# Decoder layer on one core: the decay denominators move from the attention output to q, and a matmul with the identity replaces a VectorE sum

## The chip, the cores and the metric

The kernel runs on one core of one Trainium2 chip. The metric is device time in microseconds. The five engines have queues of their own: TensorE (PE, with its weight loads listed as PEld), VectorE (DVE), ScalarE (ACT), GpSimd (POOL) and SyncE (SP). Each runs its own instructions in program order and waits on semaphores that the others raise.

## The reference

One post-norm decoder layer on x of 2 x 512 tokens, width 128: linear attention with a causal running sum, cross attention to 77 context rows, and a mixture of eight experts plus a shared one. The change touches the first of the three:

```python
phi_q, phi_k = relu(q) + EPS, relu(k) + EPS          # 16 heads of 8
kv = einsum('bhnd,bhne->bhnde', phi_k, v)
S = cumsum(kv, axis=2)                               # over the 512 tokens
out = einsum('bhnd,bhnde->bhne', phi_q, S)
scale = (softplus(alpha_log) + 1e-6) * (softplus(beta_log) + 1e-6) * sqrt(8)   # one per head
denom = maximum(scale * pos, EPS)                    # pos = 1 .. 512
out = out / denom
x = layernorm(x + out @ proj_w.T)
```

The denominator depends on the token and the head alone, so it may be applied to q or to the output.

## The kernel before

The 1024 tokens are eight tiles of 128 tokens (t = 0 to 7). The program is a software pipeline written out by hand: each engine has a `step(i)` that lists its pieces in a fixed order, and `at(lag, piece)` runs a piece for tile i - lag. In step i the linear attention works on tile i, the cross attention on tile i - 1, and the experts on tiles i - 2 and i - 3. Steps -6 to 2 also hold the preparation of the weights. There is no scheduler: the order in the lists is the order of each queue.

For one tile the linear attention goes like this. `qkv` (PE) makes q, k into bank aM and v into bank aS. `phi_qk` (DVE, L1069) writes phi = relu + EPS for q and k. `outer` (POOL, L405, two halves) makes the products of k with v; ACT rounds them (L552), POOL takes the rest (`outer_rest`, L410), and `prefix` (PE) sums both over the tokens with a triangular matrix into aS. `weighted_prefix` (DVE, L1078, two halves) multiplies by q, `sum_d` (DVE, L1084) sums over d into o_in. Beside this, `turn_q` (PE) transposes q (L773) and makes the tile's k-transposed-v product, `keep_q` (ACT, L559) copies both to qTs, and `earlier_tiles` (PE) multiplies q by the state of the tiles before. `add_earlier` (DVE, L1090) adds this to o_in, `over_denominator` (DVE, L1094) multiplies by the reciprocal denominators inv_den, `turn_o` (PE, L797) transposes the result, `keep_o` (ACT, L563) copies it, and `proj` (PE) projects it. `norm1` (DVE) and `rsqrt1` (POOL, L427 to L432) follow.

POOL's step begins with the two halves of `outer`, then `rsqrt2` (L451, L453) of tile i - 2, which gives `scale_x2` (DVE, L1146) its factor, and with it `turn_x2` (PE, L856). Line L696 is the helper through which all plain matmuls go.

Of the kernel before, what the change touches and what calls it, by code (L numbers as in the profile page):

```python
# [24 lines left out]
ALU = mybir.AluOpType  # L25
# [3 lines left out]
P = 128  # L29
B, T, D = 2, 512, 128  # L30
# [3 lines left out]
H, HD = 16, 8  # L34
# [24 lines left out]
def nth(t, k=0, n=1):  # L59

    return n * t + (k + 1)


def wait_before(eng, signal, t, n=1):

    if t > 0:
        eng.wait_ge(signal, n * t)


def is_first(t):  # L70
    return t == 0


def turns(i):


    def at(lag, piece, *args):
        t = i - lag
        if 0 <= t < TILES:
            piece(t, *args)  # L80

    def once(step, piece, *args):
        if i == step:
            piece(*args)
    return at, once
# [9 lines left out]
def decoder_layer(nc, x, xT, first, ctx, decay, k, q, wv, wo, wup, wdown, out):  # L95
    with ExitStack() as stack:
        def sb(name, shape, dt=F32):
            return stack.enter_context(nc.sbuf_tensor(name, shape, dt))

        def bank(name):  # L100
            return stack.enter_context(nc.psum_tensor(name, [P, BANK], F32))

        def sem(name):
            return stack.enter_context(nc.semaphore(name))
# [18 lines left out]
        ident = sb("ident", [P, P])  # L123
# [11 lines left out]
        inv_den = sb("inv_den", [P, TILES, H])  # L135
# [16 lines left out]

        xTt = sb("xTt", [D, P])
        phi = sb("phi", [P, 2 * D])
        o_sum = sb("o_sum", [P, D])
        v = sb("v", [P, D])
        kv = sb("kv", [P, H, HD, HD])
        kv_high = sb("kv_high", [P, 2, BANK], F32R)
# [1 line left out]
        qTs = sb("qTs", [P, 2 * P])  # L160
        state = sb("state", [D, D])
        state_t = sb("state_t", [D, D])
        qS = sb("qS", [P, H, HD, HD])
        o_in = sb("o_in", [P, D])
        o = sb("o", [P, D])
        oT = sb("oT", [D, P])
        r1 = sb("r1", [P, D])
        stat1 = sb("stat1", [P, 6])
# [51 lines left out]
        aS, aM, b0, b1 = bank("aS"), bank("aM"), bank("b0"), bank("b1")  # L220
# [18 lines left out]
            sem("above_link"), sem("choose_link"), sem("pool_prep"), sem("state_link"))  # L239
        var1_link, var2_link, var3_link = sem("var1_link"), sem("var2_link"), sem("var3_link")  # L240

        qkv_done, phi_ready, o_sum_ready, v_ready = sem("qkv_done"), sem("phi_ready"), sem("o_sum_ready"), sem("v_ready")
        kv_ready, kv_high_ready, kv_low_ready = sem("kv_ready"), sem("kv_high_ready"), sem("kv_low_ready")
        qT_done, qT_ready, inter_done, state_ready = sem("qT_done"), sem("qT_ready"), sem("inter_done"), sem("state_ready")
        S_done, qS_ready, o_in_ready, o_ready = sem("S_done"), sem("qS_ready"), sem("o_in_ready"), sem("o_ready")
        oT_done, oT_ready, proj_done, r1_ready = sem("oT_done"), sem("oT_ready"), sem("proj_done"), sem("r1_ready")
        var1_ready, rstd1_ready, z_ready, x1_ready = (
            sem("var1_ready"), sem("rstd1_ready"), sem("z_ready"), sem("x1_ready"))
# [57 lines left out]
        def halves(j):  # L306

            return slice(j * H // 2, (j + 1) * H // 2)
# [34 lines left out]
        def _(pool):  # L343
# [50 lines left out]
                                   ALU.subtract).then_inc(wup_low_ready, 1)  # L394


            def outer(t, j):

                if j == 0:
                    pool.wait_ge(phi_ready, nth(t))  # L400
                    pool.wait_ge(v_ready, nth(t))
                n = [P, H // 2, HD, HD]
                k_ = phi[:, D:].rearrange("p (h d) -> p h d", d=HD)[:, halves(j), :].unsqueeze(2).to_broadcast(n)
                v_ = v[:, :].rearrange("p (h e) -> p h e", e=HD)[:, halves(j), :].unsqueeze(3).to_broadcast(n)
                pool.tensor_tensor(kv[:, halves(j), :, :], k_, v_, ALU.mult).then_inc(kv_ready, 1)  # L405
# [69 lines left out]
            def step(i):  # L475
                at, once = turns(i)
                at(0, outer, 0)
                at(0, outer, 1)
                at(2, rsqrt2)
                at(1, xn_rest)  # L480
                at(0, outer_rest, 0)
                at(2, x2_rest)
                once(1, wup_rest, 4)
                at(2, experts_above)
                once(-2, rsqrt_context)
                at(0, outer_rest, 1)
                once(0, wup_rest, 0)
                once(0, wup_rest, 1)
                once(2, wup_rest, 6)
                once(2, wup_rest, 7)  # L490
                once(0, wup_rest, 2)
                once(-3, first_constants)
                once(1, wup_rest, 5)
                at(1, normalise, 0)
                at(1, normalise, 1)
                at(1, normalise, 2)
                once(-1, more_constants)
                at(0, update_state)
                at(3, rsqrt3)
                once(2, wup_rest, 8)  # L500
                once(0, wup_rest, 3)
                at(0, rsqrt1)

            steps(step, -3, 3)

        @block.scalar
        def _(act):
# [52 lines left out]

            def keep_o(t):
                act.wait_ge(oT_done, nth(t))
                act.copy(oT[:, :], aS[:, 0:P]).then_inc(oT_ready, 1)  # L563


            def xn_full(t):
# [127 lines left out]
        def _(pe):  # L694
            def mm(ps, lhsT, rhs, start=True, stop=True):
                return pe.matmul(ps, lhsT, rhs, start=start, stop=stop)  # L696
# [73 lines left out]
            def turn_q(t):  # L770

                pe.wait_ge(phi_ready, nth(t))
                pe.transpose(aM[:, 0:P], phi[:, 0:D], ident[:, :])  # L773
                pe.wait_ge(v_ready, nth(t))
                mm(aM[:, P:2 * P], phi[:, D:], v[:, :]).then_inc(qT_done, 1)

            def earlier_tiles(t):

                if is_first(t):
                    pe.wait_ge(pool_const, 3)  # L780
                pe.wait_ge(qT_ready, nth(t))
                wait_before(pe, state_ready, t)
                mm(aM[:, 2 * P:3 * P], qTs[:, 0:P], state[:, :]).then_inc(inter_done, 1)

            def prefix(t, j):

# [6 lines left out]
                mm(aS[:, :], causal_r[:, :], kv_low[:, j, :], start=False).then_inc(S_done, 1)  # L793

            def turn_o(t):
                pe.wait_ge(o_ready, nth(t))
                pe.transpose(aS[:, 0:P], o[:, :], ident[:, :]).then_inc(oT_done, 1)  # L797

            def proj(t):
                if is_first(t):  # L800
# [175 lines left out]
        def _(dve):  # L976
# [11 lines left out]
            link = linked(dve_prep)  # L988
# [23 lines left out]
            def decay_scale():  # L1012
                link(dve.tensor_scalar(sp_p[:, :], sp_p[:, :], SOFTPLUS_EPS, None, ALU.add))
                link(dve.tensor_tensor(sp_w[:, 0:H], sp_p[:, 0:H], sp_p[:, H:], ALU.mult))
                link(dve.tensor_scalar(sp_w[:, 0:H], sp_w[:, 0:H], float(HD) ** 0.5, None, ALU.mult))
                dve.wait_ge(pool_const, 2)
                n = [P, TILES, H]
                link(dve.tensor_tensor(inv_den[:, :, :], sp_w[:, 0:H].unsqueeze(1).to_broadcast(n),
                                       pos[:, :].unsqueeze(2).to_broadcast(n), ALU.mult))
                link(dve.tensor_scalar(inv_den[:, :, :], inv_den[:, :, :], DEN_EPS, None, ALU.max))  # L1020
                link(dve.reciprocal(inv_den[:, :, :], inv_den[:, :, :]))

            def context_stats():
                dve.wait_ge(ld["ctx"], 16)
# [40 lines left out]


            def phi_qk(t):
                dve.wait_ge(qkv_done, nth(t))
                dve.tensor_scalar(phi[:, :], aM[:, 0:2 * D], 0.0, PHI_EPS, ALU.max, ALU.add).then_inc(phi_ready, 1)  # L1069

            def weighted_prefix(t, j):

                if j == 0:
                    dve.wait_ge(phi_ready, nth(t))
                dve.wait_ge(S_done, nth(t, j, 2))
                q_ = phi[:, 0:D].rearrange("p (h d) -> p h d", d=HD)[:, halves(j), :].unsqueeze(2).to_broadcast(
                    [P, H // 2, HD, HD])
                dve.tensor_tensor(qS[:, halves(j), :, :], q_, aS[:, :].rearrange("p (h e d) -> p h e d", d=HD, e=HD),  # L1078
                                  ALU.mult).then_inc(qS_ready, 1)

            def sum_d(t):
# [1 line left out]
                dve.wait_ge(qS_ready, nth(t, 1, 2))  # L1083
                dve.tensor_reduce(o_in[:, :].rearrange("p (h e) -> p h e", e=HD),  # L1084
                                  qS[:, :, :, :], X, ALU.add).then_inc(o_in_ready, 1)

            def add_earlier(t):
                dve.wait_ge(inter_done, nth(t))
                dve.wait_ge(o_in_ready, nth(t))
                dve.tensor_tensor(o_sum[:, :], o_in[:, :], aM[:, 2 * P:3 * P], ALU.add).then_inc(o_sum_ready, 1)  # L1090

            def over_denominator(t):
                dve.wait_ge(o_sum_ready, nth(t))
                dve.tensor_tensor(o[:, :].rearrange("p (h d) -> p h d", d=HD),  # L1094
                                  o_sum[:, :].rearrange("p (h d) -> p h d", d=HD),
                                  inv_den[:, bass.ds(t, 1), :].rearrange("p a h -> p (a h)").unsqueeze(2)
                                  .to_broadcast([P, H, HD]), ALU.mult).then_inc(o_ready, 1)

            def norm1(t):

# [102 lines left out]
            def step(i):  # L1203
                at, once = turns(i)
                at(0, phi_qk)
                at(3, hidden, 4)
                at(3, gate_g, 5)
# [40 lines left out]
                at(1, invert, 1)  # L1248
                at(0, sum_d)
                at(2, gate_g, 2)  # L1250
                at(0, add_earlier)
                at(1, invert, 2)
                at(0, over_denominator)
                once(1, prep_copy, 21)
                at(2, gate_g, 3)
                at(2, hidden, 2)
# [49 lines left out]
```

## Time and profile before

| what | value |
|---|---|
| median of three runs | 201.19 us (197.63, 201.19, 204.88) |
| profiled execution | 197.39 us, its span 195.6 us |
| busy: PE / PEld / DVE / ACT / POOL | 180.3 / 159.5 / 142.5 / 126.7 / 114.0 us |
| a step once the weights are prepared | about 18.3 us |

The span is what the profiler records from the first to the last instruction; 1.8 us lie around it. A step is read from the distance of the same instruction in two tiles. Busy time is an average over stages: PE is 92% busy over the span, and without a break from 61 to 152 us.

### The profile page before, as it was taken

Reading aid. Unit: us, or ns where it says so; the run is one execution under the profiler, and the core shown is the slowest. Engines: PE = TensorE matmul, PEld = TensorE weight load, DVE = VectorE, ACT = ScalarE, POOL = GpSimd, SP = SyncE. Lnnn points to the kernel's source line nnn. Section 1 sums busy time; section 2 is a strip of 40 time slices with the busy share of each in tenths; the row PEclk is TensorE's granted clock in tenths of the full one; section 3 lists DMA queues with packets and bytes.
Section 4 is the critical chain, followed back from the end, with each engine's and each line's share of the span. In section 5 each row is a group of like instructions: output and inputs, shape, how many; then the busy total and the mean of one; then the engine's idle time right before and its main releaser. Section 6 shows DMA issues by size and latency. Waiting matters only on the chain.

```text
span 195.6 us, 3891 instructions
## 1 busy us (share of the span) xinstructions
PE 180.3 (92%) x1188; PEld 159.5 (82%) x1188; DVE 142.5 (73%) x490; ACT 126.7 (65%) x508; POOL 114.0 (58%) x203
## 2 busy tenths in 40 slices
PE   6899989886979999999999999999999998999691
PEld 6797778774869989989899899889889888987580
DVE  2865773965796898699679967986898686575642
ACT  2238336966875797589659957975897479354240
POOL 3629868578859657774785588558657424130101
PEclk9999999998799999999999999999999999999998
DMA  4996000000000000000000000000000000000000
GB/s 117 335 412 265 3 15 0 2 18 0 0 0 17 0 2 2 17 0 0 3 27 0 3 17 27 0 0 5 13 2 5 9 4 0 3 13 0 0 15 15
DMA packets 3790, 6.69 MB, mean 34 GB/s; under 512 B 556, under 2 KB 2553, under 8 KB 3769
## 3 DMA queue, kind: packets, MB, share of 16 engines
q1 hardware_dynamic: 3624, 6.42, 9.5%
q8 instruction: 9, 0.15, 0.3%
q14 instruction: 13, 0.10, 0.2%
q10 hardware_dynamic: 144, 0.02, 0.1%
HBM read 5.91 MB, written 0.52 MB: 33 GB/s over the span
## 4 chain that ended last, share of the span: by engine, by line
PE 79%; DVE 8%; ACT 4%; DMA 4%; issue 2%; POOL 1%; SPq 1%; POOLq 0%; DVEq 0%
PE c L696 23%; PE b L696 18%; PE y L696 14%; PE c L892 6%; PE aS L696 5%; PE b L837 5%; PE aM L696 5%; DMA wv_sb<-in_wv 4%; ACT probs L585 2%; PE b L856 1%; DVE hid L1185 1%; DVE o_in L1084 1%; SPq L313 1%; ACT hT L628 1%; ACT th L620 1%
## 5 line engine op out<-in xcount | busy, mean ns | idle before, releaser
L585 ACT ACTIVATE probs<-b,top 128x77 f32<-128x77 f32 x128 | 40.2, 351 | 0.8 <-DVE top L1127 0.8
L446 POOL TENSOR_TENSOR probs<-probs,rden 128x462 f32<-128x462 f32 (+1 forms) x24 | 21.0, 875 | 24.2 <-DVE rden L1133 24.2
L696 PE MATMUL y<-wdown_sb,hT 128*128 128x128 f32 x224 | 32.9, 278 | 0.0
L628 ACT COPY hT<-c 128x384 f32<-128x384 f32 (+1 forms) x40 | 18.7, 466 | 21.1 <-PE c L892 21.1
L696 PEld LDWEIGHTS y<-wdown_sb,hT 128*128 128x128 f32 x224 | 29.8, 191 | 1.5
L585 ACT ACTIVATION_READ_ACCUMULATOR probs<-b,top 128x1 f32 x128 | 29.6, 232 | 0.0
L696 PE MATMUL c<-wup_high,x2T_high 128*128 128x384 f32 x72 | 28.0, 389 | 1.2 <-ACT hT L628 1.0
L620 ACT ACTIVATE th<-c 128x192 f32<-128x192 f32 x72 | 25.2, 352 | 6.0 <-PE c L696 5.4
L1177 DVE SCALAR_TENSOR_TENSOR act_g<-th,c 128x192 f32<-128x192 f32 x72 | 23.4, 342 | 6.6 <-ACT th L620 6.5
L696 PE MATMUL c<-wup_low,x2T_high 128*128 128x384 f32 x72 | 24.4, 339 | 0.0
L1185 DVE SCALAR_TENSOR_TENSOR hid<-act_g,comb,c 128x192 f32<-128x192 f32 x64 | 24.1, 407 | 0.4
L696 PE MATMUL c<-wup_high,x2T_low 128*128 128x384 f32 x72 | 24.2, 337 | 0.0
L892 PE MATMUL c<-ident,hid 128*128 128x128 f32 x112 | 19.3, 277 | 2.9 <-DVE hid L1185 2.9
L410 POOL TENSOR_TENSOR kv_low<-kv,kv_high 128x512 fp32r<-128x512 f32 x16 | 20.5, 1283 | 0.6 <-ACT kv_high L552 0.4
L405 POOL TENSOR_TENSOR kv<-phi,v 128x512 f32<-128x512 f32 x16 | 17.0, 1086 | 4.8 <-DVE phi L1069 4.3
L696 PE MATMUL b<-VW,PT 128*128 128x128 f32 x160 | 19.2, 275 | 0.0
L696 PEld LDWEIGHTS b<-VW,PT 128*128 128x128 f32 x160 | 18.6, 192 | 0.0
L696 PEld LDWEIGHTS c<-wup_high,x2T_high 128*128 128x128 f32 x72 | 13.9, 193 | 5.4 <-ACT hT L628 4.4
L892 PEld LDWEIGHTS c<-ident,hid 128*128 128x128 f32 x112 | 13.5, 143 | 4.5 <-DVE hid L1185 4.1
L1127 DVE TENSOR_REDUCE top<-b 128x6 f32<-128x462 f32 (+1 forms) x24 | 13.9, 580 | 3.8 <-PE b L696 3.8
L552 ACT CAST kv_high<-kv 128x512 fp32r<-128x512 f32 x16 | 10.0, 625 | 8.8 <-POOL kv L405 8.8
L837 PE MATMUL b<-ident,probs 128*128 128x128 f32 x80 | 13.3, 281 | 1.0 <-POOL probs L446 1.0
(173 smaller groups left out, 411.9 us busy)
## 6 DMA issues: line engine op xcount, KB each, us to landing
wup_sb<-in_wup SPq DMA_DIRECT2D x3, 576.0 KB, 10.1
wdown_sb<-in_wdown SPq DMA_DIRECT2D x1, 896.0 KB, 12.8
q_sb<-in_q SPq DMA_DIRECT2D x1, 581.0 KB, 6.1
wo_sb<-in_wo SPq DMA_DIRECT2D x1, 512.0 KB, 7.7
x_sb<-in_x SPq DMA_DIRECT2D x1, 512.0 KB, 8.5
out<-out_sb SPq DMA_DIRECT2D x8, 64.0 KB, 1.6
xTt<-in_xT SPq DMA_DIRECT2D x7, 64.0 KB, 2.3
k_sb<-in_k SPq DMA_DIRECT2D x1, 384.8 KB, 4.9
```

The costliest lines, as they stand in the source:

```text
L405: pool.tensor_tensor(kv[:, halves(j), :, :], k_, v_, ALU.mult).then_inc(kv_ready, 1)
L410: pool.tensor_tensor(kv_low[:, j, :], kv[:, halves(j), :, :].rearrange("p h e d -> p (h e d)"), kv_high[:, j, :].bitcast(F32), ALU.subtrac ...
L446: pool.tensor_tensor(w, w, rden[:, h0:h1].unsqueeze(2).to_broadcast([P, h1 - h0, S]), ALU.mult).then_inc(p_ready, 1)
L585: last = act.activation(probs[:, h * S:(h + 1) * S], (b0, b1, b0)[g][:, (h - h0) * S:(h - h0 + 1) * S], ACT.Exp, bias=top[:, h:h + 1], acc ...
L620: act.activation(th[:, e % 3, :], c[e % 3][:, 0:HALF], ACT.Tanh, scale=0.5).then_inc(th_ready, 1)
L628: act.copy(hT[:, p, 0:w], c[2 * p % 3][:, 0:w]).then_inc(hT_ready, 1)
L696: return pe.matmul(ps, lhsT, rhs, start=start, stop=stop)
L837: last = pe.transpose((b1, b0, b1)[g][:, (j - j0) * P:(j - j0 + 1) * P], probs[:, j * P:(j + 1) * P], ident[:, :])
L892: last = pe.transpose(c[2 * p % 3][0:w, j * P:(j + 1) * P], hid[:, p, j * P:j * P + w], ident[:, :])
L1127: dve.tensor_reduce(top[:, h0:h1], ps, X, ALU.max, negate=True).then_inc(max_ready, 1)
L1177: dve.scalar_tensor_tensor(act_g[:, e % 3, :], th[:, e % 3, :], 1.0, c[e % 3][:, 0:HALF], ALU.add, ALU.mult).then_inc(gated_ready, 1)
L1185: dve.scalar_tensor_tensor(hid[:, e // 2, e % 2 * HALF:(e % 2 + 1) * HALF], act_g[:, e % 3, :], comb[:, e:e + 1] if e < E else 0.5, c[e % ...
```

## The change

q is multiplied by the reciprocal denominators on POOL in a new piece `scale_q`, between the two halves of `outer`. The result qn takes the place of q in the transpose and in `weighted_prefix`. `earlier_tiles` swaps its operands, so that the product with the state comes out transposed, and leaves its sum in PSUM open; `turn_o` adds o_in to it, transposed, with a matmul by the identity. `add_earlier` and `over_denominator` go. `turn_q` makes its two products in the other order.

```diff
@@ pool
+            def scale_q(t):
+
+                if is_first(t):
+                    pool.wait_ge(scales_ready, 1)
+                pool.wait_ge(phi_ready, nth(t))
+                wait_before(pool, qT_done, t)
+                wait_before(pool, qS_ready, t, 2)
+                pool.tensor_tensor(qn[:, :].rearrange("p (h d) -> p h d", d=HD),
+                                   phi[:, 0:D].rearrange("p (h d) -> p h d", d=HD),
+                                   inv_den[:, t, :].unsqueeze(2).to_broadcast([P, H, HD]), ALU.mult).then_inc(qn_ready, 1)
...
                 at(0, outer, 0)
+                at(0, scale_q)
                 at(0, outer, 1)
...
             def keep_o(t):
                 act.wait_ge(oT_done, nth(t))
-                act.copy(oT[:, :], aS[:, 0:P]).then_inc(oT_ready, 1)
+                act.copy(oT[:, :], aM[:, 2 * P:3 * P]).then_inc(oT_ready, 1)
...
                 pe.wait_ge(phi_ready, nth(t))
-                pe.transpose(aM[:, 0:P], phi[:, 0:D], ident[:, :])
                 pe.wait_ge(v_ready, nth(t))
-                mm(aM[:, P:2 * P], phi[:, D:], v[:, :]).then_inc(qT_done, 1)
+                mm(aM[:, P:2 * P], phi[:, D:], v[:, :])
+                pe.wait_ge(qn_ready, nth(t))
+                pe.transpose(aM[:, 0:P], qn[:, :], ident[:, :]).then_inc(qT_done, 1)
...
-                mm(aM[:, 2 * P:3 * P], qTs[:, 0:P], state[:, :]).then_inc(inter_done, 1)
+                mm(aM[:, 2 * P:3 * P], state[:, :], qTs[:, 0:P], stop=False).then_inc(inter_done, 1)
...
             def turn_o(t):
-                pe.wait_ge(o_ready, nth(t))
-                pe.transpose(aS[:, 0:P], o[:, :], ident[:, :]).then_inc(oT_done, 1)
+                pe.wait_ge(o_in_ready, nth(t))
+                mm(aM[:, 2 * P:3 * P], o_in[:, :], ident[:, :], start=False).then_inc(oT_done, 1)
...
-                link(dve.reciprocal(inv_den[:, :, :], inv_den[:, :, :]))
+                dve.reciprocal(inv_den[:, :, :], inv_den[:, :, :]).then_inc(scales_ready, 1)
...
             def phi_qk(t):
+                wait_before(dve, qn_ready, t)
                 dve.wait_ge(qkv_done, nth(t))
...
                 if j == 0:
-                    dve.wait_ge(phi_ready, nth(t))
+                    dve.wait_ge(qn_ready, nth(t))
...
-                q_ = phi[:, 0:D].rearrange("p (h d) -> p h d", d=HD)[:, halves(j), :].unsqueeze(2).to_broadcast(
+                q_ = qn[:, :].rearrange("p (h d) -> p h d", d=HD)[:, halves(j), :].unsqueeze(2).to_broadcast(
...
                 at(0, sum_d)
                 at(2, gate_g, 2)
-                at(0, add_earlier)
                 at(1, invert, 2)
-                at(0, over_denominator)
```

The instruction order shows this at three places. First PE in step 0, where tile 0's q is turned; y and c are banks of the weight preparation, b<-ident is a filler product. Before:

```order
L696 MATMUL c<-kvT,q_sb 128x154 x2
L773 MATMUL aM<-ident,phi 128x128 [waits phi_ready]
L696 MATMUL aM<-v,phi 128x128 [waits v_ready]
L696 MATMUL b<-ident 128x128 [waits prep_dve]
L696 MATMUL y<-kvT,q_sb 128x154 x3
```

The same place after the change:

```order
L707 MATMUL c<-kvT,q_sb 128x154 x2
L707 MATMUL aM<-v,phi 128x128 [waits v_ready,phi_ready]
L787 MATMUL aM<-ident,qn 128x128 [waits qn_ready]
L707 MATMUL b<-ident 128x128 [waits prep_dve]
L707 MATMUL y<-kvT,q_sb 128x154 x3
```

The transpose has moved behind the other product and waits for POOL's qn instead of DVE's phi.

Second POOL at the start of step 2, from `outer` of tile 2 to the rest of kv. Before:

```order
L405 TENSOR_TENSOR kv<-phi,v 128x512 [waits v_ready,phi_ready]
L405 TENSOR_TENSOR kv<-phi,v 128x512
L451 TENSOR_TENSOR var<-mv,var_eps 128x1 [waits var2_ready]
L453 TENSOR_TENSOR rstd<-var,minus_half 128x1 [waits var2_link]
L438 TENSOR_TENSOR xnT_low<-xnT,xnT_high 128x128 [waits xn_high_ready]
```

After:

```order
L415 TENSOR_TENSOR kv<-phi,v 128x512 [waits v_ready,phi_ready]
L403 TENSOR_TENSOR qn<-phi,inv_den 128x128 [waits qS_ready,qT_done,phi_ready]
L415 TENSOR_TENSOR kv<-phi,v 128x512
L461 TENSOR_TENSOR var<-mv,var_eps 128x1 [waits var2_ready]
L463 TENSOR_TENSOR rstd<-var,minus_half 128x1 [waits var2_link]
L448 TENSOR_TENSOR xnT_low<-xnT,xnT_high 128x128 [waits xn_high_ready]
```

One instruction of 128x128 has come between the two halves of the outer product, and all that POOL does later in the step stands behind it.

Third DVE at the end of the attention of one tile. Before:

```order
L1084 TENSOR_REDUCE o_in<-qS 128x128 [waits qS_ready]
L1177 SCALAR_TENSOR_TENSOR act_g<-th,c 128x192 [waits th_ready]
L1090 TENSOR_TENSOR o_sum<-o_in,aM 128x128 [waits o_in_ready,inter_done]
L1133 RECIPROCAL rden<-den 128x4 [waits exp_ready]
L1094 TENSOR_TENSOR o<-o_sum,inv_den 128x128 [waits o_sum_ready]
L1177 SCALAR_TENSOR_TENSOR act_g<-th,c 128x192 [waits th_ready]
```

After:

```order
L1097 TENSOR_REDUCE o_in<-qS 128x128 [waits qS_ready]
L1178 SCALAR_TENSOR_TENSOR act_g<-th,c 128x192 [waits th_ready]
L1134 RECIPROCAL rden<-den 128x4 [waits exp_ready]
L1178 SCALAR_TENSOR_TENSOR act_g<-th,c 128x192 [waits th_ready]
```

Two instructions of each tile are gone, and `invert` (rden) stands one place nearer to `sum_d`.

## Rows read from the trace of the kernel before

**Rows 1.** The page: busy time (share of the span); shares of the ending chain, by engine.

```profile
PE 180.3 (92%) x1188; PEld 159.5 (82%) x1188; DVE 142.5 (73%) x490; ACT 126.7 (65%) x508; POOL 114.0 (58%) x203
PE 79%; DVE 8%; ACT 4%; DMA 4%; issue 2%; POOL 1%; SPq 1%; POOLq 0%; DVEq 0%
```

**Rows 2.** Chain of waits through one late step: start us, us, engine, tile, line.

```profile
100.16 0.11 PE aM L773
...
102.24 0.32 PE b L856
...
112.26 0.11 PE aS L797
113.81 0.22 PE aM L696 x2
```

**Rows 3.** Timeline, POOL, late step: start us, us, what, xcount, [idle before <-releaser].

```profile
95.21 0.40 POOL L420 TENSOR_TENSOR state<-state_t,keep 128x128 f32<-128x128 f32 x1
...
98.14 2.14 POOL L405 TENSOR_TENSOR kv<-phi,v 128x512 f32<-128x512 f32 x2
100.86 0.20 POOL L451 TENSOR_TENSOR var<-mv,var_eps 128x1 f32<-128x1 f32 x1 [0.58 <-DVE mv L1064]
112.43 0.46 POOL L416 TENSOR_TENSOR state_t<-qTs,same_head 128x128 f32<-128x128 f32 x1
```

**Rows 4.** Timeline, DVE, the same step.

```profile
99.02 0.34 DVE L1113 TENSOR_SCALAR z<-r,mv,rstd 128x128 f32<-128x128 f32 x1
...
109.80 1.18 DVE L1084 TENSOR_REDUCE o_in<-qS 128x128 f32<-128x1024 f32 x1
111.15 0.28 DVE L1090 TENSOR_TENSOR o_sum<-o_in,aM 128x128 f32<-128x128 f32 x1
111.52 0.18 DVE L1133 RECIPROCAL rden<-den 128x4 f32<-128x4 f32 x1
111.61 0.26 DVE L1094 TENSOR_TENSOR o<-o_sum,inv_den 128x128 f32<-128x128 f32 x1
```

**Rows 5.** Timeline, PE and ACT, the same step.

```profile
100.38 0.30 PE L809 MATMUL b<-ident,z 128*128 128x128 f32 x1
...
111.20 0.28 ACT L585 ACTIVATION_READ_ACCUMULATOR probs<-b,top 128x1 f32 x1
```

**Rows 6.** Start of tile 0: POOL's timeline, then the chain of waits.

```profile
13.41 2.09 POOL L405 TENSOR_TENSOR kv<-phi,v 128x512 f32<-128x512 f32 x2 [4.34 <-DVE phi L1069]
...
14.59 0.22 PE aM L696 x2
...
23.64 0.28 PE aS L797
```

**Rows 7.** Chain of waits, end of tile 1 in step 1.

```profile
37.76 1.10 DVE o_in L1084
...
39.63 0.33 PE aS L797
```

**Rows 8.** Timelines of steps 1 and 2: PE, DVE, POOL, ACT.

```profile
38.94 0.63 PE L837 MATMUL b<-ident,probs 128*128 128x128 f32 x4 [0.74 <-POOL probs L446]
...
27.14 1.08 DVE L1113 TENSOR_SCALAR z<-r,mv,rstd 128x128 f32<-128x128 f32 x1
57.04 0.17 DVE L1133 RECIPROCAL rden<-den 128x4 f32<-128x4 f32 x1
...
27.04 2.12 POOL L405 TENSOR_TENSOR kv<-phi,v 128x512 f32<-128x512 f32 x2
45.65 0.20 POOL L451 TENSOR_TENSOR var<-mv,var_eps 128x1 f32<-128x1 f32 x1 [0.35 <-DVE mv L1064]
...
56.62 0.21 ACT L585 ACTIVATION_READ_ACCUMULATOR probs<-b,top 128x1 f32 x1
```

**Rows 9.** Stretches: us, busy time of PE, PEld, DVE, ACT, POOL; granted clock; DMA.

```profile
48.00:51.00 3.00, 3.00 (x10) 2.65 (x10) 2.05 (x7) 3.00 (x16) 2.15 (x5) 0.50 0.00 0
97.50:115.80 18.30, 18.30 (x130) 16.72 (x130) 15.39 (x55) 14.04 (x60) 12.55 (x22) 1.00 0.04 10
```

More of the change, by code:

```diff
@@ L154, in decoder_layer @@
         phi = sb("phi", [P, 2 * D])
-        o_sum = sb("o_sum", [P, D])
+        qn = sb("qn", [P, D])
         v = sb("v", [P, D])
@@ L164, in decoder_layer @@
         o_in = sb("o_in", [P, D])
-        o = sb("o", [P, D])
         oT = sb("oT", [D, P])
@@ L240, in decoder_layer @@
         var1_link, var2_link, var3_link = sem("var1_link"), sem("var2_link"), sem("var3_link")
-        qkv_done, phi_ready, o_sum_ready, v_ready = sem("qkv_done"), sem("phi_ready"), sem("o_sum_ready"), sem("v_ready")
+        qkv_done, phi_ready, qn_ready, v_ready = sem("qkv_done"), sem("phi_ready"), sem("qn_ready"), sem("v_ready")
         kv_ready, kv_high_ready, kv_low_ready = sem("kv_ready"), sem("kv_high_ready"), sem("kv_low_ready")
         qT_done, qT_ready, inter_done, state_ready = sem("qT_done"), sem("qT_ready"), sem("inter_done"), sem("state_ready")
-        S_done, qS_ready, o_in_ready, o_ready = sem("S_done"), sem("qS_ready"), sem("o_in_ready"), sem("o_ready")
+        S_done, qS_ready, o_in_ready, scales_ready = sem("S_done"), sem("qS_ready"), sem("o_in_ready"), sem("scales_ready")
         oT_done, oT_ready, proj_done, r1_ready = sem("oT_done"), sem("oT_ready"), sem("proj_done"), sem("r1_ready")
@@ L1085, in sum_d @@
                                   qS[:, :, :, :], X, ALU.add).then_inc(o_in_ready, 1)
[L1087 to L1097, printed above, removed]
             def norm1(t):
```

## The prediction

> **What bounds the kernel now.** I began with the page: PE is busy 92% of the span and 79% of the ending chain runs through it, against 8% through DVE and 1% through POOL [rows 1]. An average hides stages, so the table of stretches came next: between 97.50 and 115.80 us, one late step, PE is busy 18.30 of 18.30 us at a granted clock of 1.00 [rows 9]. Then the chain through that step: what one piece costs the next is read there, since it shows no overlap. A transpose of 128x128 takes 0.11 us (L773, L797), and an ordinary fp32 matmul of the same size takes 0.22 us, as two entries [rows 2]. Only one piece of the change's neighbourhood hides a wait: `turn_x2` (L856) is a transpose too, and lasts 0.32 us, so PE waits 0.21 us there for DVE's x2, which waits for `rsqrt2` on POOL [rows 2, 3].
>
> So in the late steps a term counts fully if it lies on PE, and not at all on DVE or POOL unless it makes PE wait. In steps 0 to 2, where the weights are still prepared, PE does wait, and those three places are costed one by one.
>
> **The change, part by part.**
>
> *More PE work.* `turn_o` was a transpose, 0.11 us. It becomes an fp32 matmul with the identity, 0.22 us [rows 2]. That is 0.11 us in each of eight tiles, all on PE. The swapped operands of `earlier_tiles` leave its shape, 0.22 us, as it is. Late steps 3 to 7: 5 x 0.11 = 0.55 us.
>
> *The price of qn on POOL.* No row shows this product, but POOL multiplies 128x128 by a broadcast operand in 0.40 us (L420) and by a full one in 0.46 us (L416) [rows 3]. qn has a broadcast operand; I take 0.40. From above the 128x512 product bounds it, 2.14 us for two, so 1.07 us each [rows 3]; from below nothing, since POOL must read both operands.
>
> The Trainium skill, GPSIMD Engine Reference, section 3.1 (Elementwise — side-by-side cycle accounting), has GpSimd about 1.96 times slower than VectorE on an elementwise product, which speaks against moving this one. The DVE rows here are 0.26 to 0.28 us [rows 4], so by that rule an estimate is 0.51 to 0.55 us; the trace's own POOL row is lower, and it decides. By the rule the sum below would be about 0.3 us larger.
>
> *The wait for qn, late steps.* The two outer products begin at 98.14 and take 2.14 us: the first ends at 99.21, so qn is there at 99.61, plus some 0.05 us for the signal. PE now makes the k-v product first, at 100.16 (where the transpose stood), and needs qn at 100.38 [rows 2, 3]. It is 0.7 us early: nothing is added. If the cover went, PE would stop in `turn_q` and the z transpose and the expert products behind it with it.
>
> *What stands behind qn on POOL.* The second outer product ends at 100.68 instead of 100.28. POOL was idle 0.58 us before L451 at 100.86 [rows 3], so 0.40 fits, and x2 is not later. ScalarE's rounding of the second half comes long after.
>
> *Removed DVE work.* `add_earlier` and `over_denominator` go, 0.28 and 0.26 us [rows 4]. In the late step o was ready at 111.61 + 0.26 = 111.87, and PE came to `turn_o` at 112.26 [rows 2, 4]; it did not wait. `invert` gains nothing either: it started at 111.52, when ScalarE's exponentials had just ended at 111.20 + 0.28 = 111.48 [rows 4, 5]. DVE merely idles longer. Zero.
>
> *The other new waits* end long before their reader: `phi_qk` and `scale_q` wait for signals of the tile before; `weighted_prefix` reads qn about 5 us after it is there. `keep_o` reads another bank at the same size. Zero.
>
> *Step 0.* Here qn is late. The first outer product starts at 13.41 and takes half of 2.09 us: 14.46; with 0.40 and 0.05, PE may begin at 14.91. A transpose that begins on a wait takes about 0.33 us to its end, as L797 did at 39.63 [rows 6, 7]: 15.24. Before, both products were done at 14.59 + 0.22 = 14.81 [rows 6]. So 0.43 us are lost. PE has no gap in the chain from there to `turn_o` at 23.64, and `proj`, `norm1` and the next qkv hang on that, so it is passed on; `turn_o` adds its 0.11. Sum 0.54.
>
> *Step 1, a gain.* o_in ended at 38.86, but o only later, and L797 ran from 39.63 to 39.96, though PE's products before it ended at 38.94 + 0.63 = 39.57 [rows 7, 8]. Now `turn_o` follows at once, two passes: 39.57 + 0.22 = 39.79. Gain 0.17.
>
> *Step 2, one each way.* POOL's gap before L451 is only 0.35 us there [rows 8], so x2, for which PE then waits, comes 0.05 us later, say 0.07 with the instruction's start. At the end of the step rden stood behind `add_earlier` and began at 57.04, while its exponentials had ended at 56.62 + 0.21 = 56.83 [rows 8]. Without it some 0.15 us sooner, and PE was waiting for what POOL makes of it; PE's own longer `turn_o` lies inside that wait. Sum -0.08.
>
> **Sum.** 0.55 + 0.54 - 0.17 - 0.08 = +0.84 us. The profiled execution would go from 197.39 to 198.2. It lies 3.8 us under the median, and the three timed runs span 197.63 to 204.88, so the forecast for a median is 201.19 + 0.84 = 202.0 us, 0.4% longer. With a price of nothing for qn and the extra pass hidden, the change is worth -0.25 us; with 0.70 for the product (between its neighbours) step 0 adds 0.30 more and x2 comes 0.12 later in each of steps 3 to 7 and 0.3 in step 2, about +2.0. The forecast's own range is so 200.9 to 203.2.
>
> **The rivals.**
>
> *GpSimd holds up x2 (slower).* Point of decision: the qn product takes more than 0.58 us, POOL's gap before L451 [rows 3]. At 1.07 us, x2 comes 0.49 later in steps 3 to 7 and 0.72 in step 2: 3.2 us; step 0 loses 0.67 more. 0.84 + 3.2 + 0.7 = +4.7: 205.9, 2.3% slower. For: PE already waits there. Against: the two POOL rows of the same size, 0.40 and 0.46.
>
> *DVE's z is kept out by POOL (a little slower).* In step 1 `scale_z` took 1.08 us, from 27.14, while the outer product ran from 27.04; in the late step it took 0.34 us and ended at 99.36, just after the first outer product [rows 4, 8]. It got in between two POOL instructions. If three of them in a row left it no opening, z would end with the second outer product, 100.68 + 0.15, and `turn_z` would start at 100.88 and not 100.38 [rows 5]: 0.50 us, less the 0.21 that PE waits later anyway, in five steps, is 1.5: +2.3, 203.5 us. The Trainium skill, SBUF — State Buffer, "Who interferes with whom", calls the port that the two engines share an exclusive lock under which the later one fully blocks; the 1.08 us row agrees. Against: both rows show z entering at the first boundary.
>
> *DVE's sum was what the loop waited for (faster).* If `turn_o` came sooner by all that lay from o_in's end (109.80 + 1.18 = 110.98) to o's end (111.87), 0.89 us, in eight tiles, it would be -7.1 + 0.9 = -6.2: 195.0 us, 3.1% faster. Against: PE reached L797 0.39 us after o was ready [rows 2, 4].
>
> *The clock (either sign).* After PE's idle time around 46 us the granted clock was 0.50 from 48 to 51 us, the lower level of 1.2 GHz, and cost up to 1.5 us [rows 9]. Shifted gaps may take away such a stretch or bring one more: 200.5 or 203.5.
>
> *The change does less than it says:* the rows of the order show two DVE instructions fewer and one on POOL more, so I give it nothing.
>
> **How the numbers follow.** Forecast 0.64; z kept out 0.08; clock 0.12, both within 2% of before; GpSimd 0.05; DVE's sum 0.05; and 0.06, half on each side, for scatter of the runs beyond the bound. Two per cent is about what a measurement of this kernel can tell from no change. Hence faster 0.08, within 2% 0.84, slower 0.08. The time 202.0 is the forecast's. A median of the changed kernel scatters as the runs before did, which is wider than the change's own bounds: 197.6 to 204.9, with GpSimd, DVE's sum and the scatter left outside.
>
> **What would show it.** Right: L797's successor with twice the entries and 0.22 us in the chain; qn near 0.40 us; in late steps no PE wait in `turn_q`, the L451 successor still preceded by some 0.18 us of idle POOL, a step longer by 0.11; in step 0 a PE stop of about 0.4 us before the transpose of qn; in step 1 no wait before `turn_o`. Wrong: a qn product over 0.58 us, a growing wait at `turn_x2`, z later than 99.6 in the step's own time, or a step shorter than before.

## The result and the profile after

The changed kernel is a little slower. Its median is 202.54 us (197.36 to 210.73, 14 runs), beside 203.52 us (196.68 to 207.42, 14 runs) of the kernel before in the same comparison. The two medians stand the other way round, because in many executions of either kernel the granted clock is lower for longer (in the traces below that show it, 7 to 27 us at 1.2 GHz within the first 66 us); the ratio, like the times of every experiment with more than one run, leaves those out and is 1.0053, with a 95% interval of 1.0027 to 1.0079, and of such traces only stretches at a granted clock of 1.00 are read. The ratio makes about 1.05 us (0.53 to 1.56) on the 197.4 us of the profiled execution.

The profiled execution took 197.36 us with a span of 195.6 us, as good as before. The page of after, busy time and the ending chain:

```profile
PE 180.1 (92%) x1196; PEld 159.0 (81%) x1196; DVE 140.0 (72%) x474; ACT 126.4 (65%) x508; POOL 116.7 (60%) x211
PE 72%; DVE 9%; POOL 6%; ACT 4%; DMA 4%; issue 3%; SPq 1%; POOLq 0%; DVEq 0%
```

Against [rows 1] PE has 8 instructions more (the second pass of eight `turn_o`; a pass is one matmul entry of the trace), DVE 16 fewer and POOL 8 more. POOL's share of the chain grew from 1% to 6%. That share alone is no cost: a chain counts whatever ended last, and the wait is in the steps below.

The equal spans hide two differences that cancel. Stretches of after, columns as in [rows 9]:

```profile
45.00:48.00 3.00, 1.29 (x9) 0.88 (x8) 1.46 (x6) 1.34 (x4) 2.92 (x6) 1.00 0.00 0
48.00:51.00 3.00, 3.00 (x16) 2.22 (x14) 2.42 (x8) 3.00 (x15) 2.18 (x5) 1.00 0.00 0
97.50:115.80 18.30, 18.30 (x131) 16.67 (x130) 15.04 (x54) 13.96 (x61) 12.82 (x23) 1.00 0.03 9
```

The same place of before, ahead of the half-clock row in [rows 9]:

```profile
45.00:48.00 3.00, 1.27 (x6) 0.75 (x6) 1.19 (x6) 1.41 (x6) 2.57 (x5) 0.97 0.00 0
```

PE idles as long in both (1.27 and 1.29 us busy of 3.00). Before, the granted clock then fell to 0.50 from 48 to 51 us; after, it stayed at 1.00. In two kernels below, whose step 2 is nearly that of after (one pass, and qn first in tile 0), PE has the same idle time (1.30 and 1.29 us busy) and the clock falls all the same, to 0.50 and 0.51 from 48.40 us on. Here is the one with one pass:

```profile
45.00:48.00 3.00, 1.30 (x8) 0.88 (x8) 1.46 (x6) 1.35 (x4) 2.92 (x6) 1.00 0.00 0
48.40:51.00 2.60, 2.60 (x8) 2.25 (x8) 1.83 (x6) 2.60 (x13) 1.77 (x5) 0.50 0.00 0
```

The other executions of the changed kernel had a mean granted clock of 0.991 at most, and this one 0.996. So this execution was spared, and nothing shows that the change cured it. To compare without this luck, both kernels were also run with PE's idle time in step 2 filled, as described below. The distances between the same instructions then are, in us. The mark in the first rows is v, which ACT copies as soon as the qkv products of a tile are done; phi is released by the same signal, but in the changed kernel it starts later by itself, as shown below, and would blur the rows.

| stretch | before | before, filled | after | after, filled |
|---|---|---|---|---|
| v of tile 0 to v of tile 1 (step 0) | 13.38 | 13.38 | 13.95 | 13.94 |
| v of tile 1 to v of tile 2 (step 1) | 16.15 | 16.15 | 16.03 | 16.02 |
| v of tile 2 to v of tile 3 (step 2) | 18.64 | 17.64 | 17.43 | 17.58 |
| v of tile 3 to `turn_x2` of tile 1 | 4.60 | 4.62 | 4.60 | 4.60 |
| `turn_x2` of tile 1 to that of tile 7 | 107.94 | 107.95 | 108.63 | 108.71 |
| sum | 160.71 | 159.74 | 160.64 | 160.85 |

The marks of the first row, ACT's timelines of before and of after:

```profile
12.90 0.27 ACT L547 COPY v<-aS 128x128 f32<-128x128 f32 x1
26.27 0.27 ACT L547 COPY v<-aS 128x128 f32<-128x128 f32 x1 [0.90 <-PE aS L696]
...
12.96 0.27 ACT L558 COPY v<-aS 128x128 f32<-128x128 f32 x1
26.91 0.27 ACT L558 COPY v<-aS 128x128 f32<-128x128 f32 x1 [0.89 <-PE aS L707]
```

At full clock the change costs 160.85 - 159.74 = 1.11 us, close to the 1.05 of the timed ratio. It is paid in step 0 (+0.56) and in the late steps (+0.76), and a little comes back between (-0.13, -0.06, -0.02). The products that fill the idle time have a price of their own: in the changed kernel, at a clock of 1.00 with and without them, step 2 took 17.58 and 17.43. What they cost in the kernel before is not known, so 1.11 may be too much; after unfilled against before filled gives 0.90.

**Step 0.** Chain of waits of after, start us, us, engine, tile, line; L787 is the transpose of qn, the pair on aM at 24.11 the new `turn_o`:

```profile
14.53 0.38 POOL qn L403
...
14.95 0.33 PE aM L787
...
24.11 0.43 PE aM L707 x2
```

PE stops for qn. From the start of phi, which begins with v in tile 0, to the end of both q products there are now 15.28 - 12.96 = 2.32 us, where it was 14.81 - 12.90 = 1.91 [rows 6]: 0.41 us lost. `turn_o` takes 0.43 us where L797 took 0.28 [rows 6], 0.15 more. Together they are the 0.56 us of the table.

**Steps 1 and 2**, from the same chain: `turn_o` of tile 1, then x2's factor (L461), and the reciprocal at the end of step 2.

```profile
39.63 0.63 PE b L849 x4
40.26 0.22 PE aM L707 x2
...
45.15 1.02 POOL kv L415
46.17 0.20 POOL var L461
...
56.42 0.14 DVE rden L1134
56.56 0.07 issue
56.63 0.71 POOL probs L456
```

`turn_o` follows PE's products (39.63 + 0.63 = 40.26) with no wait; the wait in front of L797 [rows 7] is gone. POOL begins L461 as the second outer product ends, and x2 is not later for it: from v of tile 2 to `turn_x2` of tile 0 it takes 4.60 us before and after. At the end of the step rden stands at 56.42, right behind act_g, and POOL starts 0.07 us behind its end.

**A late step.** Chain of after, the same columns:

```profile
100.09 0.11 PE aM L787
...
101.94 0.33 PE b L868
...
111.35 0.59 PE b L849 x4
111.95 0.22 PE aM L707 x2
```

The transpose of qn takes 0.11 us, without a stop. `turn_x2` (L868) takes 0.33 us, and L856 took 0.32 in [rows 2]. `turn_o` takes 0.22 us, directly behind the products before it. POOL's timeline and DVE's z in that step:

```profile
97.92 1.07 POOL L415 TENSOR_TENSOR kv<-phi,v 128x512 f32<-128x512 f32 x1 [0.20 <-DVE phi L1082]
98.94 0.45 POOL L403 TENSOR_TENSOR qn<-phi,inv_den 128x128 f32<-128x128 f32 x1
99.36 1.06 POOL L415 TENSOR_TENSOR kv<-phi,v 128x512 f32<-128x512 f32 x1
100.56 0.20 POOL L461 TENSOR_TENSOR var<-mv,var_eps 128x1 f32<-128x1 f32 x1
...
98.79 0.34 DVE L1114 TENSOR_SCALAR z<-r,mv,rstd 128x128 f32<-128x128 f32 x1
```

qn ends at 99.39, 0.70 us before PE reads it. The outer product ends at 100.42 and L461 begins at 100.56, 0.14 us later, where 0.58 us of idle time stood before [rows 3]. z ends at 99.13, soon after the first outer product.

**A wait that I had priced at zero.** phi (DVE) and v (ACT) are both released by the same signal, the end of the qkv products. Before, they began at the same time in every tile. After, phi began 0.07 us later in tiles 1 to 3 and 5 to 7, and 0.43 in tile 4. Timelines of ACT and DVE: before in tile 4, then after in tile 4 and in tile 5:

```profile
79.36 0.27 ACT L547 COPY v<-aS 128x128 f32<-128x128 f32 x1 [0.54 <-PE aS L696]
79.36 0.42 DVE L1069 TENSOR_SCALAR phi<-aM 128x256 f32<-128x256 f32 x1 [0.92 <-PE aS L696]
...
78.78 0.27 ACT L558 COPY v<-aS 128x128 f32<-128x128 f32 x1 [0.53 <-PE aS L707]
79.21 0.42 DVE L1082 TENSOR_SCALAR phi<-aM 128x256 f32<-128x256 f32 x1 [1.37 <-PE aS L707]
...
97.34 0.27 ACT L558 COPY v<-aS 128x128 f32<-128x128 f32 x1 [0.53 <-PE aS L707]
97.42 0.42 DVE L1082 TENSOR_SCALAR phi<-aM 128x256 f32<-128x256 f32 x1 [1.01 <-PE aS L707]
```

### The profile page after: what moved, and what is told of

Read it like the earlier page. It is cut to its first block, busy times and chain, and to the rows that moved or that the text cites. A ratio compares the mean times of both kernels' runs of the same rounds, so it can differ in the third digit from the quotient of the medians.

```text
span 195.6 us, 3913 instructions
## 1 busy us (share of the span) xinstructions
PE 180.1 (92%) x1196; PEld 159.0 (81%) x1196; DVE 140.0 (72%) x474; ACT 126.4 (65%) x508; POOL 116.7 (60%) x211
## 4 chain that ended last, share of the span: by engine, by line
PE 72%; DVE 9%; POOL 6%; ACT 4%; DMA 4%; issue 3%; SPq 1%; POOLq 0%; DVEq 0%
PE c L707 21%; PE b L707 15%; PE y L707 14%; PE c L904 6%; PE b L849 5%; PE aM L707 5%; PE aS L707 4%; DMA wv_sb<-in_wv 4%; POOL kv L415 3%; ACT probs L596 3%; PE b L868 1%; DVE hid L1186 1%; DVE qS L1091 1%; DVE top L1128 1%; DVE act_g L1178 1%
```

## The experiments

### What the late steps pay: one pass instead of two

`turn_o` becomes a transpose of o_in again, and the sum with the earlier tiles is left out.

```diff
-                mm(aM[:, 2 * P:3 * P], o_in[:, :], ident[:, :], start=False).then_inc(oT_done, 1)
+                pe.transpose(aS[:, 0:P], o_in[:, :], ident[:, :]).then_inc(oT_done, 1)
...
-                act.copy(oT[:, :], aM[:, 2 * P:3 * P]).then_inc(oT_ready, 1)
+                act.copy(oT[:, :], aS[:, 0:P]).then_inc(oT_ready, 1)
```

> The changed kernel with turn_o turned back into a transpose, of o_in alone, into the old bank; the sum over the earlier tiles is left out of the output. Theory (PE sets the late steps, and the second pass of turn_o is what they pay): a late step falls from 18.38 to 18.28 us, 5 to 7 tiles x 0.10 = 0.5 to 0.8 us off the changed kernel, ratio to the kernel before 1.001 to 1.003. Rival (the product on GpSimd, or the new wait ahead of phi, is what the late steps pay): the step stays at 18.38, ratio about 1.005.

Measured: 197.77 and 197.84 us, ratio to before 1.0045 (0.9956 to 1.0133), so unclear in time. The steps tell it: a late step took 18.28 us, as before, and not 18.38. Its chain in such a step:

```profile
112.12 0.60 PE b L849 x4
112.72 0.11 PE aS L809
112.83 0.64 PE y L707 x4
```

One pass of 0.11 us, with no wait ahead of it. All late steps are those of before, except the one with tile 4's late phi, which took 18.46 us. So the late steps pay for the second pass, and one of them some 0.2 us more. DVE's two instructions are still gone here, and POOL still makes qn, and the step is that of before: together, the work taken off DVE and qn on POOL are worth nothing in the late steps.

### Step 0: qn ahead of the outer products

```diff
+                once(0, scale_q, 0)
                 at(0, outer, 0)
-                at(0, scale_q)
+                if i > 0:
+                    at(0, scale_q)
                 at(0, outer, 1)
```

> The changed kernel with scale_q ahead of the first outer product in tile 0 only. Theory (step 0 loses about 0.41 us because PE waits for qn behind a 1.06 us outer product): the transpose of qn follows its neighbour without a stop, the rounding of the first half comes 0.4 us later and still before PE's prefix, or at most 0.1 after it; 0.3 to 0.4 us off the changed kernel, ratio 1.003 to 1.004, late step unchanged at 18.38. Rival (the 0.41 us are made up by later waits anyway): no difference at tile 1's qkv.

Measured: 197.94, 198.06 and 200.39 us, ratio 1.0095 (0.9922 to 1.0268), unclear. From v of tile 0 to v of tile 1 it took 13.73 us, against 13.95 of the change and 13.38 of before. The chain of waits:

```profile
14.12 0.42 PE aM L709 x2
14.54 0.11 PE aM L789
...
16.99 0.11 issue
17.10 0.70 PE aS L709 x2
```

The stop in front of the transpose (L789) is gone, but only 0.22 of its 0.41 us came back. The outer products stand one product further back in POOL's queue, and PE now waits 0.11 us for the first triangular product at 17.10. What is left over before (0.35) is the second pass (0.15), this 0.11, and 0.09 that I cannot place.

### The same product on DVE

`scale_q` moves to DVE, behind `phi_qk`; the wait ahead of phi falls away, since DVE now writes qn itself.

```diff
             def phi_qk(t):
-                wait_before(dve, qn_ready, t)
                 dve.wait_ge(qkv_done, nth(t))
...
+            def scale_q(t):
+                wait_before(dve, qT_done, t)
+                dve.wait_ge(phi_ready, nth(t))
+                dve.tensor_tensor(qn[:, :].rearrange("p (h d) -> p h d", d=HD),
...
                 at(0, phi_qk)
+                at(0, scale_q)
...
                 at(0, outer, 0)
-                at(0, scale_q)
                 at(0, outer, 1)
```

> The changed kernel with the product qn on VectorE, right behind phi, instead of on GpSimd; the wait ahead of phi goes with it. Theory A (the two engines do not hinder each other much there): qn takes about 0.26 to 0.30 us, VectorE has 0.5 us idle before norm2, no stop in step 0; 0.4 us off the changed kernel, ratio about 1.003, late step 18.38. Theory B (a VectorE product with two inputs in SBUF and GpSimd's outer product, both started by phi, exclude each other): qn lasts until the outer product ends, about 1.1 us, x2 comes 0.5 to 1 us later in each step, late step 18.9 to 19.4 us and ratio 1.02 to 1.03; or, if VectorE is first, the outer product starts 0.3 us later and little happens.

Measured: 200.25 to 201.80 us, ratio 1.0203 (1.0094 to 1.0311); a late step took 19.13 us, 0.75 more than with qn on POOL. Timelines of one step, DVE, POOL and PE:

```profile
110.81 1.19 DVE L1074 TENSOR_TENSOR qn<-phi,inv_den 128x128 f32<-128x128 f32 x1
...
110.78 2.14 POOL L404 TENSOR_TENSOR kv<-phi,v 128x512 f32<-128x512 f32 x2
...
113.09 0.55 PE L892 MATMUL c<-ident,hid 128*128 128x128 f32 x3 [0.62 <-DVE hid L1180]
```

A DVE product of this size, also with both operands in SBUF, took 0.26 us in [rows 4]; here it took 1.19 us, and ended at 112.00, just after the first outer product (110.78 + 1.07 = 111.85). hid stands behind it on DVE, and PE waits 0.62 us for hid; the other 0.13 of the step I cannot place. So GpSimd, the slower engine for this product, is a better place for it than DVE right behind phi; another moment on DVE was not tried. The Trainium skill, SBUF — State Buffer, "Who interferes with whom", says that a DVE instruction with both inputs in SBUF contends with a GpSimd instruction that reads SBUF. This row agrees, with 1.19 instead of 0.26 us.

### How much room POOL has: qn made twice

```diff
                 wait_before(pool, qS_ready, t, 2)
+                pool.tensor_tensor(qn_spare[:, :].rearrange("p (h d) -> p h d", d=HD),
```

> The changed kernel with the product qn made twice in a row on GpSimd, the first into a spare tile. Theory (GpSimd's product is hidden only while it fits the 0.58 us that GpSimd was idle before the reciprocal root of norm2): 0.84 us do not fit, x2 comes 0.26 to 0.30 later, late step about 18.65 us, step 0 stops 0.42 us longer, together 2 to 2.5 us on top of the changed kernel, ratio 1.015 to 1.018. Rival (PE hides all of it): 0.4 us more from step 0 alone, late step 18.38, ratio 1.007.

Measured: 200.52 us, without a ratio. A late step took 18.58 to 18.64 us, 0.20 to 0.26 over the change, and the one with tile 4's late phi 18.93. Timelines of POOL and PE:

```profile
112.97 0.45 POOL L404 TENSOR_TENSOR qn_spare<-phi,inv_den 128x128 f32<-128x128 f32 x1
113.39 0.40 POOL L407 TENSOR_TENSOR qn<-phi,inv_den 128x128 f32<-128x128 f32 x1
113.75 1.06 POOL L419 TENSOR_TENSOR kv<-phi,v 128x512 f32<-128x512 f32 x1
114.78 0.18 POOL L465 TENSOR_TENSOR var<-mv,var_eps 128x1 f32<-128x1 f32 x1
...
116.14 0.33 PE L872 MATMUL b<-ident,x 128*128 128x128 f32 x1 [0.17 <-DVE x L1151]
```

L465 now follows the outer product without a gap, and PE waits longer in front of `turn_x2`. One product fits the 0.58 us of [rows 3]; two (0.85 us) do not, and the excess of some 0.27 us goes almost fully into the step. That is the rival "GpSimd holds up x2" at its point of decision.

### The wait at phi: left out, and in the other order

First the wait alone is left out. It is redundant, since `turn_q` of the tile before waited for qn, and stands ahead of this tile's qkv on PE.

```diff
             def phi_qk(t):
-                wait_before(dve, qn_ready, t)
                 dve.wait_ge(qkv_done, nth(t))
```

> The changed kernel without the wait for qn_ready ahead of phi (VectorE has waited for the same signal before, in weighted_prefix of the tile before, so nothing is left unordered). Theory (that second wait makes phi start 0.08 us later than v in every tile, and 0.43 in tile 4): phi and v start together again, the step that begins at tile 4 loses its extra 0.2 us, step 0 its 0.08; 0.3 us off the changed kernel, ratio 1.002 to 1.004, late step 18.38. Rival (the 0.36 us pause in tile 4 has another cause): phi of tile 4 stays late.

Then both waits stay, in the other order:

```diff
             def phi_qk(t):
-                wait_before(dve, qn_ready, t)
                 dve.wait_ge(qkv_done, nth(t))
+                wait_before(dve, qn_ready, t)
```

> The changed kernel with the two waits ahead of phi in the other order, qkv_done first and qn_ready second. Theory (the first of two waits is what the instruction after it must be started behind, so it matters which signal comes last): the order changes the 0.07 us by which phi starts after v; to 0.00 if the second wait was the costly one. Rival (any second wait costs 0.07 us): 0.07 as before, and 0.43 once.

Measured: without the wait 198.76 us, without a ratio; with the order swapped one run, 205.45 us. In both phi started with v again, within 0.01 us, in all eight tiles. ACT and DVE of the kernel with the waits swapped:

```profile
86.90 0.27 ACT L558 COPY v<-aS 128x128 f32<-128x128 f32 x1 [0.53 <-PE aS L707]
86.90 0.42 DVE L1082 TENSOR_SCALAR phi<-aM 128x256 f32<-128x256 f32 x1 [0.95 <-PE aS L707]
```

So a second wait does not delay phi here by itself. The 0.07 us come up when the signal that arrives late is the last of the two.

The 0.43 of tile 4 is 0.07 and a pause of 0.36; it is 0.43 in all five kernels whose DVE program is that of the change. In the kernel without the wait such a pause stands elsewhere on DVE, in front of norm2's r:

```profile
125.03 0.34 DVE L1113 TENSOR_SCALAR z<-r,mv,rstd 128x128 f32<-128x128 f32 x1
126.30 0.29 DVE L1139 TENSOR_TENSOR r<-x,b 128x128 f32<-128x128 f32 x1 [0.94 <-PE b L707]
```

The idle time is 0.94 us there, and 0.51 at the same place of a late step of the change; that one step took 18.73 us. With the waits swapped no tile shows the pause.

The traces tell more about it. If DVE's entries are counted, those of its waits included, the late phi of tile 4 is the 192nd in all five kernels, and the late r above the 320th. In three traces of kernels that have no wait at phi and a DVE program of another length (qn on DVE, and the last version below without and with the added products) the 192nd is r of norm1, and it begins 0.40 to 0.42 us after the entry before it; in the seven other tiles it begins after 0.04 to 0.05. DVE of the last of them, the 192nd entry and the same line a step later:

```profile
77.40 0.29 DVE L1122 TENSOR_TENSOR r<-x_sb,aM 128x128 f32<-128x128 f32 x1 [0.33 <-issue]
95.33 0.29 DVE L1122 TENSOR_TENSOR r<-x_sb,aM 128x128 f32<-128x128 f32 x1
```

The step around it took 18.31 us, nearly the usual 18.27 to 18.29. So the pause seems to go with a place in DVE's sequence of entries rather than with the wait at phi, and what it costs depends on the instruction that it meets. It is not seen everywhere: with the waits swapped phi of tile 4 is the 192nd too and starts with v, and in the kernel before the 192nd, a statistics instruction, begins only 0.07 us later than usual. What causes it stays open.

The late steps tell what the 0.07 is worth: 18.38 to 18.41 us without the wait, 18.41 to 18.42 with the swapped order, 18.38 to 18.40 in the change. It costs nothing there that could be seen, and nothing in step 0, whose 0.56 us are filled by the stop and the second pass. The pause of tile 4 makes one step of the change longer than its neighbours, by 0.17 to 0.19 us.

### The luck of the clock: PE's idle time in step 2 filled

Eleven products into a bank that is free are added to the kernel before, 7 in front of x2's wait and 4 in front of the expert's.

```diff
+            def fill(products):
+                bank_prepared(3)
+                for n in range(products):
+                    mm(y[:, 0:P], ident[:, :], ident[:, :])
...
                 at(1, turn_z)
+                once(2, fill, 7)
...
+                once(2, fill, 4)
                 at(2, turn_hidden, 0)
```

> The kernel before with eleven more filler products on TensorE in step 2: seven in the 1.56 us wait for x2 and four in the 1.06 us wait for the first hidden rows; 0.22 us each. Theory (the stretch at 1.2 GHz from 48 to 51 us follows from TensorE's idle time there and costs about 1 us): no such stretch in steps 2 and 3, 0.5 to 1.2 us off the kernel before, ratio 0.994 to 0.998. Rival (the stretch has to do with other idle times, or the fillers are in the way): the stretch stays, or moves, ratio 1.000 to 1.003.

Measured: 197.35 us, without a ratio. Its stretches:

```profile
45.00:48.00 3.00, 2.79 (x25) 2.44 (x23) 1.66 (x7) 1.43 (x3) 2.57 (x6) 1.00 0.00 0
48.00:51.00 3.00, 3.00 (x15) 2.25 (x16) 2.08 (x7) 2.75 (x13) 2.18 (x5) 1.00 0.00 0
```

The granted clock is 1.00 where [rows 9] show 0.50 (1.2 GHz). From tile 0's v to tile 7's `turn_x2` it took 159.74 us instead of 160.71: the half clock had cost at least 0.97 us in the profile of before (what the products themselves cost would come on top), and this is what made the two profiles look equal. The changed kernel with the same products:

> The changed kernel with the same eleven fillers as e9_before_fill, so that the two can be compared from tile 0's phi to tile 7's turn_x2 at the full granted clock. Theory (the change costs what its parts add up to, and the granted clock has no part in it): 160.5 to 160.8 us against 159.74, so 0.8 to 1.0 us more, late step 18.38. Rival (part of the loss comes with the clock): under 0.5 us more.

Measured, one run of 201.04 us: 160.85 us in that stretch, 1.11 more and a little over what was expected; its parts stand in the table above.

### A version that keeps the useful half

q is scaled on POOL, first in tile 0; the sum with the earlier tiles goes back to one DVE instruction, `turn_o` to a transpose, and the wait at phi is left out.

```diff
+            def add_earlier(t):
+                dve.wait_ge(inter_done, nth(t))
+                dve.wait_ge(o_in_ready, nth(t))
+                dve.tensor_tensor(o[:, :], o_in[:, :], aM[:, 2 * P:3 * P], ALU.add).then_inc(o_ready, 1)
...
-                mm(aM[:, 2 * P:3 * P], o_in[:, :], ident[:, :], start=False).then_inc(oT_done, 1)
+                pe.transpose(aS[:, 0:P], o[:, :], ident[:, :]).then_inc(oT_done, 1)
```

> Half of the change: q is scaled on GpSimd (ahead of the outer product in tile 0), no wait ahead of phi, but the earlier tiles are added on VectorE and turn_o is a transpose as before; only over_denominator is gone. Theory (the matmul's second pass, the stop in step 0 and the wait ahead of phi are all that the change costs): late step 18.28, phi with v, no stop in step 0; the small gains of steps 1 and 2 remain, 0.1 to 0.3 us; ratio 0.997 to 1.001. Rival (the product on GpSimd has a price of its own): late step over 18.3, ratio above 1.002.

The same with the eleven products:

> The half change of e8_sum_on_dve with the fillers of e9_before_fill. Theory: the two add up, ratio 0.991 to 0.998. Rival: as there, each by itself.

Measured: 196.67 and 197.36 us, ratio to before 0.9954 (0.9884 to 1.0024); with the products 196.43, 196.82 and 197.10 us, ratio 0.9954 (0.9867 to 1.0041). The late steps are 18.27 to 18.31 us, as before. From tile 0's v to tile 7's `turn_x2` the filled one took 159.71 us, against 159.74 of the filled kernel before. Both intervals hold 1, so this version is not shown to beat the kernel before; undoing the second pass, the stop in step 0 and the wait at phi together takes the late steps' loss of the change away.

## Why the prediction was right or wrong, point by point

**Where it failed: "How the numbers follow".** The prediction gave a chance of 0.84 to a time within 2% of before, on the ground that about two per cent can be told from no change, though its own sum said +0.84 us. The comparison was good to 0.26%, and found a clear slowdown of 0.53%. The working leaned to one side: of its bounds, -0.25 to +2.0, nearly all lay above zero. The forecast should have read "slower, by about 0.4%", with no change as a rival. The absolute time was also set on a median of three runs; fourteen runs of the same kernel gave 203.52 instead of 201.19 us. That 202.0 came near 202.54 says little, as the two medians even order the kernels wrongly. What can be compared is +0.84 with +1.05 (0.53 to 1.56).

**"The other new waits ... Zero" did not hold for `phi_qk`.** I argued from when the signal is there, and that was right: it had come long before. But the pair of waits delays phi by 0.07 us when the late signal is the last, and in tile 4 by 0.43. The 0.07 showed in no step; the 0.43 made one late step longer by some 0.2. Since a pause of that size also meets other instructions where this wait is gone, what the sum lacked is the pause, and not a price of the wait.

**Step 0: right, with two small misses that nearly cancel.** 0.54 forecast, 0.56 measured. The stop for qn was 0.41, for 0.43 forecast. The second pass cost 0.15 instead of 0.11, because this `turn_o` begins on a wait and I had taken the price of a stream that runs.

**The late steps: the term that was too small.** 5 x 0.11 = 0.55 forecast, 0.76 measured between the filled kernels and 0.69 between the profiles. Between the profiles the distances of `turn_x2` grew by 0.29, 0.12, 0.10, 0.09 and 0.09 us: five passes of about 0.1, as forecast, and 0.2 more in the one step that holds tile 4's pause, for which the sum had no term. One pass alone brings the other steps back to 18.28, which shows the term. With the waits swapped, and so without the pause, the five distances still grew by 0.65 in all over before filled (108.60 against 107.95): each by 0.12 to 0.14. So the whole excess is not the pause's, and the rest stays open.

**The price of qn.** 0.40 taken, 0.405 to 0.454 measured over eight tiles, median 0.444. The rows of the neighbours were the right source. The ratio of 1.96 in the Trainium skill, GPSIMD Engine Reference, section 3.1, measured there on an addition of N = 2048, gave an estimate of 0.51 to 0.55 us for this product of 128x128. The measurement is lower, and decides.

**The waits of the late steps.** That nothing waits for qn or for what stands behind it on POOL held: 0.70 us of reserve at the transpose, and 0.14 us of idle POOL before L461, where I had expected 0.18.

**Removed DVE work at zero in the late steps** held, as far as the kernel with one pass can show it: there it comes to zero together with qn on POOL.

**Steps 1 and 2.** -0.17 forecast and -0.13 measured; -0.08 forecast and -0.06 - 0.02 = -0.08 measured between the filled kernels. That the second number agrees is partly luck: x2 came no later in step 2, where 0.07 had been forecast, and the products that fill PE's idle time changed step 2 of the changed kernel by 0.15.

**The rivals.** GpSimd does hold up x2 once two products stand there; one stays below the point. z came in at the first boundary, at 99.13 us. DVE's sum was not what the loop waited for. The clock did make the two profiles differ, by some 0.97 us, which is inside the 1.5 that I had allowed, but it differs between executions of one kernel and is no effect of the change.

## What to carry to other kernels

On an engine that is never idle, price a fused operation by the passes it adds there: the matmul with the identity took the place of a DVE sum whose time was hidden, and added about 0.1 us a tile on the engine that sets the pace. Before calling a sum of half a per cent "no change", look at how finely the runs agree, and give the sign that the sum gives. Two profiles of equal length prove no equality: line up the same instructions of both and look at the granted clock of each stretch first. Take as the mark an instruction that the change leaves alone: phi, which itself started 0.07 us later, would have put that into step 0 and taken it out again further on.

## What the runs showed of the hardware that was not expected

- With two waits ahead of a DVE instruction, it started 0.07 us later when the late signal was the last of the two, and 0.00 when it was the first or the only one.
- The same idle time of PE (1.27 to 1.30 us busy of 3.00) was followed by a fall of the granted clock to 0.50 (1.2 GHz) in three executions and by 1.00 in one; with the products (2.79 us busy in the filled kernel before) it stayed at 1.00 in step 2 of the three profiles of filled kernels.
- A pause of about 0.36 us stood before DVE's 192nd entry in eight traces, whichever instruction that was (phi in five, norm1's r in three), and before the 320th in the kernel without the wait at phi; with the waits swapped none was seen, and in the kernel before it was 0.07 us. Its cause is open.
